# Two attentions in one kernel: in the middle batches the query projection moves ahead of the first attention's scores

## The chip, the cores and the metric

The kernel runs on one Trainium2 chip, on all eight of its cores. Each core computes four of the 32 batches and no core speaks to another. The metric is the device time of the slowest core in microseconds (us). An execution here is short, so the start of the program and the last batch are a large part of it.

The engines are named as the profile names them: PE is the matrix engine (TensorE), DVE is VectorE, ACT is ScalarE, POOL is GpSimd, and SP issues the DMAs. Each engine runs its own list of instructions in the order in which it is written. Engines meet only in semaphores, and an instruction whose semaphore has not come holds up everything behind it on its own engine.

## The reference

Only what is computed matters here. `x` is (32, 128, 320), `ctx_768` is (32, 128, 192). There are 8 heads of 40 numbers each; the last 4 rows of the context are set apart as `ca`.

```python
enc, ca = ctx[:, :124, :], ctx[:, 124:, :]
query, keyt, valt = x @ Wq, enc @ Wk, enc @ Wv
hs = _mha(query, keyt, valt)                      # attention A
ca_q1 = jnp.einsum('btc,th->bch', ca, Wq_ca)[:, indices, :]
ca_hs1 = _mha(ca_q1, x, x)                        # attention B
ca_q2, ca_k2, ca_v2 = ca_hs1 @ Wq, ca @ Wk_ca, ca @ Wv_ca
ca_hs2 = _mha(ca_q2, ca_k2, ca_v2)                # attention C
out = (hs + ca_hs2) @ Wout + b_out + x
```

## The kernel before

**Stages.** Three attentions run for each batch b. A is the plain one: scores (`scores_A`, 16 matmul records into `s_bank`), a maximum and a subtraction on DVE (`max_A`, `shift_A`), a transpose on PE (`transpose_scores_A`), the exponentials on ACT (`exp_A`, which writes `pA` and `p_hi`), a residue `p_lo` on POOL, and 40 small matmuls into `a_bank` (`apply_probs_A`), which belong to the batch before. B needs a maximum that is taken from a first set of scores (`scores_B`, `max_B`), turned into rows that PE transposes (`transpose_maxima`, into `b_bank`), added on DVE (`fill_queries`, `c_full`), and then scores are computed again, already shifted (`shifted_scores_B`, into `t_bank`). Its exponentials (`exp_B`) feed `apply_probs_B`. C is small: `scores_C`, then a chain of short DVE steps (`weigh_shares_C`, `add_shares_C`, `max_C`, `shift_C`, ... `normalise_C`).

**The query projection.** `project_queries(b + 1)` makes the queries of the next batch in the bank `r0`: 8 matmuls of 352 columns (L473, L474, L476). That bank is shared: the values of batch b stand in it first, so its first matmul waits for `v_copied`, that is for `copy_values(b)` on ACT. What it makes is split into parts by a small chain over ACT and DVE (`high_key_parts`, `key_residue`, `middle_key_parts`, `low_key_part`, `place_key_parts`), and only then can `transpose_queries(b + 1)` run.

**Splits.** Matrices are kept as a rounded part and a rest, so that products keep their precision. The rest is made by DVE or POOL. Among these is `low_weights(m.wout, ...)`, made once, in batch 0, from `wout`; `values_through_wout()` on PE waits for it (`wout_split`).

**Order.** All is written out by hand, for each engine a list. The loop over b runs from 0 to 2; batch 3 has its own list behind it. Batch 0 has extras: `last_rows(0 and 1)`, `mask_last_rows` and `round_v2` (keys and values of C for all four batches), `keys_behind_wq`, `project_keys(1, 0)`, `values_through_wout` on PE, and on DVE `stack_queries(1)`, four instructions that prepare the rows of B for batches 1 to 3. `transpose_maxima(b)` waits for `max_split`, and from batch 1 on for `weighted`, which `weigh_shares_C(b - 1)` gives, since both use `b_bank`.

**Ahead of `copy_values(0)` on ACT** stand, in this order, `round_x(1)`, `round_context(1)` (waits for the second load of the context) and two copies of `wout`.

Of the kernel before, what the change touches and what calls it, by code (L numbers as in the profile page):

```python
# [21 lines left out]
B_ALL, S, H, CAD, T, HEADS = 32, 128, 320, 192, 4, 8  # L22
# [7 lines left out]
NX, NC = 3, 2  # L30
# [271 lines left out]
def xattn_kernel(nc, x, xT, cT, c_rows, caT, wq, wk, wv, wkca, wvca, wqT, wout, bias, const, out, vw_parts):  # L302
# [3 lines left out]
    with ctx:  # L306
        m = tensors(nc, ctx)
# [159 lines left out]
        def _(pe):  # L467
# [159 lines left out]
            def scores_A(b, slots):  # L627

                pe.wait_ge(s.qT_copied, b + 1)
                pe.wait_ge(s.k_copied, 2 * (b // 2) + 2)  # L630
                at = (b % 2) * S
                for ch in range(PAIRS):
                    for u in slots:
                        if ch == 0:
                            pe.wait_ge(s.maxB_made, 2 * b + u + 1)
                        last = mm(m.s_bank[u][:, ch * SE:(ch + 1) * SE], m.qT[slot_rows(u), b % 2, ch, :],  # L636
                                  m.kT[slot_rows(u), b // 2, ch, at:at + SE], start=True, stop=True)
                        if ch == PAIRS - 1:
                            last.then_inc(s.sA_made, 1)
# [84 lines left out]
            for b in range(B - 1):  # L724
                scores_B(b)
                if b == 0:
                    last_rows(0, m.wkca, m.a_bank)
                project_values(b)
                if b > 0:
                    apply_probs_A(b - 1, 0)  # L730
                    apply_probs_A(b - 1, 1)
                scores_A(b, range(2))
                transpose_maxima(b)
                if b == 0:
                    last_rows(1, m.wvca, m.r1)
                    shifted_scores_B(b)
                    keys_behind_wq()
                project_queries(b + 1, range(0, 1))
                if b > 0:
                    shifted_scores_B(b)  # L740
                project_queries(b + 1, range(1, NX))
                if b > 0:
                    transpose_hs(b - 1)
                    transpose_probs_C(b - 1)
                transpose_scores_A(b, 0)
                if b == 0:
                    pe.wait_ge(s.kv2_masked, 2 * NX)
                    project_keys(1, 0, m.r1)
                apply_probs_B(b)
                transpose_queries(b + 1)  # L750
                transpose_scores_A(b, 1)
                if b == 0:
                    values_through_wout()
                else:
                    put_out_high(b - 1)
                    put_out_low(b - 1)
                    put_out_C(b - 1)
                scores_C(b)
                if b == 1:
                    pe.wait_ge(s.y_added, 1)  # L760
                    project_keys(1, 1, m.r1)
# [29 lines left out]
        def _(act):  # L791
# [129 lines left out]
            for b in range(B - 1):  # L921
                copy_values(b)
                if b > 0:
                    exp_C(b - 1)
                else:
                    round_v2()
                middle_values(b)
                if b == 0:
                    exp_B(0, 0)
                    exp_B(0, 1)  # L930
# [8 lines left out]
                middle_key_parts(b + 1)  # L939
                copy_q(b + 1)  # L940
                place_key_parts(b + 1)
                if b > 0:
# [29 lines left out]
        def _(dve):  # L972
# [226 lines left out]
            for b in range(B - 1):  # L1199
                before = b > 0  # L1200

                if before:
                    weigh_shares_C(b - 1)
                max_B(b, 1)
                if before:
                    add_shares_C(b - 1)
                    max_C(b - 1)
                high_maxima(b)
                if before:
                    shift_C(b - 1)  # L1210
                    sums_A(b - 1)
                low_maxima(b)
                if before:
                    normalise_A(b - 1)
                    add_probs_C(b - 1)
                if b == 0:
                    mask_last_rows(0, m.a_bank, m.k2blk)
                if before:
                    fill_queries(b)
                max_A(b, 0)  # L1220
                if before:
                    invert_sums_C(b - 1)
                else:
                    fill_queries(b)
                shift_A(b, 0)
                if before:
                    normalise_C(b - 1)
                if before:
                    key_residue(b + 1)
                max_A(b, 1)  # L1230
                if before:
                    low_key_part(b + 1)
                shift_A(b, 1)
                if b == 0:
                    mask_last_rows(1, m.r1, m.v2blk)
# [5 lines left out]
                    low_v2()  # L1241
                    key_residue(b + 1)
                    low_weights(m.wout, m.wout_h, m.wout_l, NX, s.wout_rounded, s.wout_split, slice(SLOT, 128))
                    low_key_part(b + 1)
                if before:
                    low_hs(b - 1)
                    low_probs_C(b - 1)
                stack_keys(b + 1)
                if before:
                    add_residual(b - 1)  # L1250
                else:
                    dve.wait_ge(s.vw_rounded, 1)
                    v.tensor_tensor(m.vw_l[:, :], m.a_bank[:, 0:H], m.vw_h[:, :], ALU.subtract).then_inc(s.vw_split, 1)
                sums_C(b)
                max_B(b + 1, 0)

# [119 lines left out]
```

## Time and profile before

| what | value |
|---|---|
| median of the runs | 74.98 us (74.93 to 75.58) |
| profiled execution, its own time | 74.45 us |
| span of its slowest core (core 1) | 72.6 us |
| the other cores' spans | 71.3 to 72.4 us |
| PE busy | 64.2 us, 88% of the span, 620 matmul records |
| DVE busy | 50.8 us, 70% |
| ACT busy | 41.2 us, 57% |
| POOL busy | 26.9 us, 37% |
| chain that ended last | PE 55%, DVE 21%, DMA 10%, issue 4%, SP queue 3%, ACT 2% |

The time lies 1.85 us above the span, which is what the profile does not see of an execution. Busy shares are averages over stages with different limits: in the first third of the span loads and splits of weights set the pace, in the middle the four engines work side by side, and behind it comes the last batch, which nothing overlaps. The records of PE overlap, since matmuls are pipelined; the time from one start to the next start is what a matmul costs in a row of them. All times below are of core 1 and count from the start of its span, unless another core is named.

### The profile page before, as it was taken

What the parts mean: (1) busy time and instruction counts of PE and PEld (TensorE: products, weight loads), DVE (VectorE), ACT (ScalarE), POOL (GpSimd) and SP (SyncE); (2) the same over time, 40 slices, a digit from 0 to 9 for tenths busy, and PEclk for the clock granted to TensorE, in tenths of its full rate; (3) what the DMA queues carried; (4) which work ended last, traced back from release to release, by engine and by line L of the source; (5) the groups of instructions that cost most, each with busy time, mean ns of one, the idle gap of its engine ahead of it and who ended that gap; (6) DMA issues with size and microseconds to landing.
All of it is one profiled execution on the core that took longest, in us unless ns stands there. A gap on an engine that the chain in (4) does not pass through costs nothing.

```text
span 72.6 us, 1731 instructions; the slowest of 8 cores (71.3 to 72.6 us)
## 1 busy us (share of the span) xinstructions
PE 64.2 (88%) x620; PEld 53.6 (74%) x620; DVE 50.8 (70%) x142; ACT 41.2 (57%) x97; POOL 26.9 (37%) x47
## 2 busy tenths in 40 slices
PE   4978636999999999899999999999999998996940
PEld 1325216998899998798977998978997996893720
DVE  3063249375769998409999833999957899799950
ACT  5252448535093858997359973439990477823100
POOL 5995000000647210288490476354066466000000
PEclk9999999999999999999999999999999999999996
DMA  0968999999982000005162002000003000000023
GB/s 5 234 143 260 286 240 241 259 288 295 384 320 78 5 0 0 0 0 179 29 170 86 0 0 99 0 0 0 0 0 98 6 0 0 0 9 0 0 74 107
DMA packets 4608, 7.07 MB, mean 97 GB/s; under 512 B 840, under 2 KB 3016, under 8 KB 4600
## 3 DMA queue, kind: packets, MB, share of 16 engines
q1 hardware_dynamic: 4600, 6.96, 33.4%
q8 instruction: 5, 0.08, 0.5%
q14 instruction: 3, 0.02, 0.2%
HBM read 5.98 MB, written 0.98 MB: 96 GB/s over the span
## 4 chain that ended last, share of the span: by engine, by line
PE 55%; DVE 21%; DMA 10%; issue 4%; SPq 3%; ACT 2%; DVEq 0%
DMA wk<-in_wk 10%; PE s_bank L636 6%; PE r L473 5%; PE t_bank L645 4%; PE r L537 4%; DVE maxA L1047 4%; PE a_bank L661 4%; PE b_bank L614 3%; PE r L474 3%; PE b_bank L606 3%; DVE shift L1080 3%; PE a_bank L548 2%; PE s_bank L575 2%; SPq L340 2%; PE r L476 2%
## 5 line engine op out<-in xcount | busy, mean ns | idle before, releaser
L445 POOL TENSOR_TENSOR p_lo<-pA,p_hi 124x512 f16<-124x512 f32 x6 | 7.0, 1165 | 11.6 <-ACT p_hi L856 10.6
L1047 DVE TENSOR_REDUCE maxB<-s_bank 128x4 f32<-128x512 f32 x8 | 5.3, 679 | 2.2 <-PE s_bank L575 2.1
L419 POOL TENSOR_TENSOR x_l<-xT,x_h 128x256 fp32r<-128x256 f32 x3 | 2.2, 732 | 11.8 <-ACT x_h L793 11.6
L1047 DVE TENSOR_REDUCE maxA<-s_bank 128x4 f32<-128x496 f32 x8 | 5.3, 664 | 1.0 <-PE s_bank L636 1.0
L636 PE MATMUL s_bank<-kT,qT 64*128 64x124 f32 x64 | 5.7, 284 | 0.0
L848 ACT ACTIVATE pB<-t_bank 128x512 f32<-128x512 f32 x8 | 4.3, 592 | 2.0 <-PE t_bank L593 2.0
L1080 DVE TENSOR_TENSOR shift<-s_bank,maxA 128x496 f32<-128x496 f32 x8 | 5.4, 670 | 0.0
L645 PE MATMUL t_bank<-ident,shift 128*124 128x128 f32 x32 | 4.9, 276 | 0.3 <-DVE shift L1080 0.3
L636 PEld LDWEIGHTS s_bank<-kT,qT 64*128 64x128 f32 x64 | 4.8, 187 | 0.3 <-issue 0.2
L1025 DVE SCALAR_TENSOR_TENSOR m_st<-r,const 128x512 bf16<-128x512 f32 x4 | 3.0, 751 | 2.9 <-PE r L537 2.8
L853 ACT ACTIVATE pA<-t_bank 124x512 f32<-124x512 f32 x8 | 4.7, 592 | 0.3 <-PE t_bank L645 0.3
L856 ACT ACTIVATE p_hi<-t_bank 124x512 f16<-124x512 f32 x8 | 4.8, 597 | 0.0
L432 POOL TENSOR_TENSOR v_lo<-v_res,v_mid 124x320 bf16<-124x320 f32 x4 | 3.1, 772 | 3.9 <-ACT v_mid L793 3.9
L711 PE MATMUL s_bank<-warm 128*128 128x512 bf16 x8 | 3.6, 631 | 1.0 <-DVE warm L974 1.0
L429 POOL TENSOR_TENSOR v_res<-v_nat,v_hi 124x320 f32<-124x320 f32 x4 | 3.1, 769 | 3.7 <-ACT v_nat L793 3.6
L661 PE MATMUL a_bank<-v_hi,p_hi 124*128 124x41 bf16 x32 | 4.4, 182 | 0.0
L606 PE MATMUL b_bank<-pB,x 128*64 128x128 f32 x64 | 4.4, 278 | 0.0
L661 PE MATMUL a_bank<-v_mid,p_lo 124*128 124x41 bf16 x32 | 4.4, 181 | 0.0
L661 PE MATMUL a_bank<-v_hi,p_lo 124*128 124x41 bf16 x32 | 4.4, 180 | 0.0
L661 PE MATMUL a_bank<-v_lo,p_hi 124*128 124x41 bf16 x32 | 4.4, 180 | 0.0
L661 PE MATMUL a_bank<-v_mid,p_hi 124*128 124x41 bf16 x32 | 4.4, 180 | 0.0
L645 PEld LDWEIGHTS t_bank<-ident,shift 128*124 128x124 f32 x32 | 3.6, 139 | 0.6 <-DVE shift L1080 0.5
(192 smaller groups left out, 214.7 us busy)
## 6 DMA issues: line engine op xcount, KB each, us to landing
x<-in_x SPq DMA_DIRECT2D x4, 256.0 KB, 9.6
xT<-in_xT SPq DMA_DIRECT2D x4, 192.0 KB, 8.3
out<-y SPq DMA_DIRECT2D x4, 160.0 KB, 1.9
wq<-in_wq SPq DMA_DIRECT2D x3, 176.0 KB, 4.3
cT<-in_cT SPq DMA_DIRECT2D x2, 256.0 KB, 7.8
wqT<-in_wqT SPq DMA_DIRECT2D x1, 512.0 KB, 7.2
wout<-in_wout SPq DMA_DIRECT2D x1, 480.0 KB, 9.4
vw<-vw_parts SPq DMA_DIRECT2D x3, 160.0 KB, 3.1
```

Source lines behind the costliest of these rows:

```text
L445: g.tensor_tensor(m.p_lo[0:SE, u, :, :], m.pA[0:SE, u, :, :], m.p_hi[0:SE, u, :, :], ALU.subtract).then_inc(s.p_split, 1)
L473: mm(dst, act_h(k), w_h[:, k, :], start=(k == 0), stop=False)
L606: last = mm(m.b_bank[slot_rows(u), ch * S:(ch + 1) * S], m.x[:, b, 2 * ch + u, :], m.pB[:, u, ch, :], start=True, stop=True)
L636: last = mm(m.s_bank[u][:, ch * SE:(ch + 1) * SE], m.qT[slot_rows(u), b % 2, ch, :], m.kT[slot_rows(u), b // 2, ch, at:at + SE], start=Tru ...
L645: last = nc.tensor.transpose(m.t_bank[u][0:SE, ch * S:(ch + 1) * S], m.shift[:, u, ch, :], m.ident[:, :])
L661: last = mm(m.a_bank[:, h * (D + 1):(h + 1) * (D + 1)], p[0:SE, u, ch, :], val[0:SE, b % 2, h, :], start=(n == 0), stop=(n == len(pairs) - 1))
L711: mm(m.s_bank[0][:, :], m.warm[:, :], m.warm[:, 0:1].to_broadcast([128, 512]), start=True, stop=True)
L848: nc.scalar.activation(m.pB[:, u, :, :], blocks(m.t_bank[u], S, PAIRS), ACT.Exp).then_inc(s.expB_made, 1)
L853: nc.scalar.activation(m.pA[0:SE, u, :, :], blocks(m.t_bank[u], SE, PAIRS), ACT.Exp).then_inc(s.expA_made, 1)
L856: nc.scalar.activation(m.p_hi[0:SE, u, :, :], blocks(m.t_bank[u], SE, PAIRS), ACT.Exp).then_inc(s.p_hi_made, 1)
L1047: v.tensor_reduce(dst, scores, AX.X, ALU.max).then_inc(sem, 1)
L1080: v.tensor_tensor(m.shift[:, u, :, :], scores_of_A(u), over(m.maxA[:, u, :], SE), ALU.subtract).then_inc(s.shifted, 1)
```

## The change

Nothing is added and nothing removed; instructions change places in the loop over batches 0 to 2, on PE, ACT and DVE. On PE `transpose_maxima(b)` and the whole of `project_queries(b + 1)` stand ahead of `scores_A(b)`, `shifted_scores_B(b)` and then `transpose_queries(b + 1)` behind it. On ACT the parts of the queries are made ahead of `exp_B`, and `copy_queries` ahead of the second `exp_A`. On DVE both maxima of B and their split come first, and the parts of the queries ahead of `max_A`. In batch 0 DVE now has the maxima of A and all that follows them behind the parts of the queries.

```diff
                     apply_probs_A(b - 1, 1)
+                else:
+                    last_rows(1, m.wvca, m.r1)
+                transpose_maxima(b)
+                project_queries(b + 1, range(NX))
                 scores_A(b, range(2))
-                transpose_maxima(b)
+                shifted_scores_B(b)
                 if b == 0:
-                    last_rows(1, m.wvca, m.r1)
-                    shifted_scores_B(b)
                     keys_behind_wq()
-                project_queries(b + 1, range(0, 1))
-                if b > 0:
-                    shifted_scores_B(b)
-                project_queries(b + 1, range(1, NX))
+                transpose_queries(b + 1)
...
                 apply_probs_B(b)
-                transpose_queries(b + 1)
                 transpose_scores_A(b, 1)
...
-                if b > 0:
-                    exp_B(b, 0)
-                    exp_B(b, 1)
-                high_key_parts(b + 1)
+                middle_key_parts(b + 1)
+                copy_q(b + 1)
+                place_key_parts(b + 1)
+                exp_B(b, 0)
+                exp_B(b, 1)
...
                 exp_A(b, 0)
                 copy_out_B(b)
+                copy_queries(b + 1)
                 exp_A(b, 1)
-                copy_queries(b + 1)
...
+                max_B(b, 1)
+                high_maxima(b)
+                low_maxima(b)
                 if before:
                     weigh_shares_C(b - 1)
-                max_B(b, 1)
```

The first place is PE in batch 0, a piece of the difference that begins behind `project_values(0)`. L548 is `last_rows(1)`, L582 `transpose_maxima`, L473 to L476 `project_queries(1)`, L636 `scores_A(0)`.

```order
+L548 MATMUL r<-caT,wvca 128x16 x6
+L582 MATMUL b_bank<-ident_bf,max_parts 128x128 [waits max_split]
+L473 MATMUL r<-wq_h,x_h 128x352 [waits v_copied,x_split,x_low]
+L474 MATMUL r<-wq_l,x_h 128x352
+L476 MATMUL r<-wq_h,x_l 128x352
+L473 MATMUL r<-wq_h,x_h 128x352
+L474 MATMUL r<-wq_l,x_h 128x352
+L476 MATMUL r<-wq_h,x_l 128x352
+L473 MATMUL r<-wq_h,x_h 128x352
+L474 MATMUL r<-wq_l,x_h 128x352
 L636 MATMUL s_bank<-kT,qT 128x124 [waits maxB_made,k_copied,qT_copied]
 L636 MATMUL s_bank<-kT,qT 128x124 [waits maxB_made]
```

The eight matmuls of the projection, the first of which waits for `v_copied`, stood behind `keys_behind_wq`; they now stand ahead of all of `scores_A(0)`, `shifted_scores_B(0)` and `keys_behind_wq`.

The second place is DVE in batch 0. Before, with the maxima and subtractions of A (`maxA`, `shift`) already nine and more rows back, this stood around the splitting of `wout`:

```order
L1007 CAST c_mid<-c_res 128x384 [waits c_step]
L1009 SCALAR_TENSOR_TENSOR c_st<-c_mid,const,c_res 128x384 [waits c_step]
L1179 TENSOR_TENSOR v_l<-v2blk,v_h 128x256 [waits v2_rounded]
L1181 TENSOR_TENSOR v_h<-v2blk,v_h 64x128
L1014 TENSOR_TENSOR m_res<-r,m_parts 128x32 [waits m_hi_made]
L1187 SCALAR_TENSOR_TENSOR wout_l<-wout,wout_h 128x640 [waits wout_rounded]
L1187 SCALAR_TENSOR_TENSOR wout_l<-wout,wout_h 64x320 [waits wout_rounded]
```

And now, in the changed kernel:

```order
L1012 TENSOR_TENSOR m_parts<-m_res,m_parts 128x8x4 [waits m_mid_made]
L1040 TENSOR_REDUCE maxA<-s_bank 128x4 [waits sA_made]
L1073 TENSOR_TENSOR shift<-s_bank,maxA 128x496 [waits maxA_made]
L1040 TENSOR_REDUCE maxA<-s_bank 128x4 [waits sA_made]
L1073 TENSOR_TENSOR shift<-s_bank,maxA 128x496 [waits maxA_made]
L1224 COPY g<-const 128x32 [waits g_zeroed]
L995 CAST c_hi<-c_raw 128x384 [waits const_loaded,c_loaded]
L997 SCALAR_TENSOR_TENSOR c_res<-c_hi,const,c_raw 128x384 [waits c_step]
L1000 CAST c_mid<-c_res 128x384 [waits c_step]
L1002 SCALAR_TENSOR_TENSOR c_st<-c_mid,const,c_res 128x384 [waits c_step]
L1018 SCALAR_TENSOR_TENSOR m_st<-r,const 128x512 [waits qT_made]
L1180 SCALAR_TENSOR_TENSOR wout_l<-wout,wout_h 128x640 [waits wout_rounded]
```

The splitting of `wout` is now behind the maxima and subtractions of A, all of `stack_queries(1)` and `stack_keys(1)` (`m_st`), and `stack_keys` has moved ahead of it.

The third place is DVE at the start of batch 1. Before:

```order
L1047 TENSOR_REDUCE maxB<-s_bank 128x4 [waits sB_made]
L1119 TENSOR_TENSOR shares<-b_bank,recB 128x256 [waits recB_made]
L1047 TENSOR_REDUCE maxB<-s_bank 128x4 [waits sB_made]
L1124 TENSOR_REDUCE s<-shares 128x32 [waits weighted]
L1129 TENSOR_REDUCE max<-s 128x8 [waits s3_made]
L1059 CAST max_parts<-maxB 128x2x4 [waits maxT_made,maxB_made]
```

And in the changed kernel:

```order
L1040 TENSOR_REDUCE maxB<-s_bank 128x4 [waits sB_made] x2
L1052 CAST max_parts<-maxB 128x2x4 [waits maxT_made,maxB_made]
L1056 TENSOR_TENSOR max_parts<-maxB,max_parts 128x2x4 [waits max_hi_made]
L1112 TENSOR_TENSOR shares<-b_bank,recB 128x256 [waits recB_made]
L1117 TENSOR_REDUCE s<-shares 128x32 [waits weighted]
L1122 TENSOR_REDUCE max<-s 128x8 [waits s3_made]
```

The parts of the maxima (`max_parts`) come four rows earlier, and `shares`, which gives `weighted`, comes behind them.

## Rows read from the trace of the kernel before

**Rows 1.** Busy time by stage, core 1: from-to, length, PE, PEld, DVE, ACT, POOL.

```profile
16.80:32.46 15.66, 15.38 (x143) 14.27 (x143) 11.15 (x27) 10.69 (x25) 5.96 (x8) 1.00 0.33 115
32.46:44.34 11.88, 11.88 (x140) 10.41 (x141) 9.40 (x28) 8.35 (x22) 7.27 (x9) 1.00 0.29 85
44.34:54.99 10.65, 10.65 (x130) 9.26 (x129) 8.87 (x25) 7.55 (x19) 4.50 (x6) 1.00 0.01 2
```

**Rows 2.** The chain that ended last, core 1: start, length, what.

```profile
15.06 0.21 PE t_bank L527
...
28.94 0.37 ACT q_nat L793
...
43.38 0.12 PE r L527
```

**Rows 3.** ACT in order of time, core 1: start, length, what.

```profile
20.08 0.63 ACT L793 ACTIVATE c_h<-cT 128x512 fp32r<-128x512 f32 x1 [2.17 <-DMA cT<-in_cT]
...
21.92 0.42 ACT L793 ACTIVATE v_nat<-r 124x320 f32<-124x320 f32 x1
```

**Rows 4.** PE in order of time, batch 0, core 1.

```profile
19.38 1.16 PE L636 MATMUL s_bank<-kT,qT 64*128 64x124 f32 x16
...
20.54 1.46 PE L548 MATMUL r<-caT,wvca 96*128 96x16 f32 x12
...
22.27 2.94 PE L559 MATMUL b_bank<-k2blk,wqT 128*128 128x128 f32 x24
...
30.27 0.40 PE L473 MATMUL a_bank<-wout_h,v_h 128*128 128x320 f32 x1
...
32.46 0.39 PE L575 MATMUL s_bank<-m_st,c_st 64*128 64x512 bf16 x2
```

**Rows 5.** DVE in order of time, batch 0, core 1.

```profile
21.94 0.66 DVE L1047 TENSOR_REDUCE maxA<-s_bank 128x4 f32<-128x496 f32 x1
...
22.64 0.67 DVE L1080 TENSOR_TENSOR shift<-s_bank,maxA 128x496 f32<-128x496 f32 x1
...
23.91 0.35 DVE L1002 CAST c_hi<-c_raw 128x384 bf16<-128x384 f32 x1
...
26.47 0.42 DVE L1179 TENSOR_TENSOR v_l<-v2blk,v_h 128x256 fp32r<-128x256 f32 x1
...
27.35 1.34 DVE L1187 SCALAR_TENSOR_TENSOR wout_l<-wout,wout_h 128x640 fp32r<-128x640 f32 x2
```

**Rows 6.** PE in order of time, batch 1, core 1.

```profile
35.84 0.23 PE L582 MATMUL b_bank<-ident_bf,max_parts 128*128 128x128 bf16 x1
35.94 0.40 PE L473 MATMUL r<-wq_h,x_h 128*128 128x352 f32 x1
...
36.62 0.41 PE L593 MATMUL t_bank<-c_full,m_st 64*128 64x128 bf16 x8
36.96 0.43 PE L473 MATMUL r<-wq_h,x_h 128*128 128x352 f32 x1
...
37.87 0.49 PE L674 MATMUL r<-ident,hs 128*128 128x128 f32 x3
```

**Rows 7.** DVE in order of time, start of batch 3, core 1.

```profile
55.42 1.29 DVE L1047 TENSOR_REDUCE maxB<-s_bank 128x4 f32<-128x512 f32 x2
56.74 0.17 DVE L1059 CAST max_parts<-maxB 128x8 bf16<-128x8 f32 x1
56.82 0.41 DVE L1119 TENSOR_TENSOR shares<-b_bank,recB 128x256 f32<-128x256 f32 x1
```

**Rows 8.** ACT in order of time, batch 1, core 1.

```profile
38.07 0.25 ACT L793 ACTIVATE m_parts<-r 128x96 bf16<-128x96 f32 x1
...
39.29 0.36 ACT L793 ACTIVATE q_nat<-m_parts 128x192 f32<-128x192 bf16 x1
```

**Rows 9.** Core 2: a stretch's busy times (behind POOL the clock), and PE in time.

```profile
8.00:9.00 1.00, 0.77 (x2) 0.50 (x2) 0.52 (x1) 0.61 (x2) 0.00 (x0) 0.50 0.94 291
...
8.23 0.66 PE L498 MATMUL r<-wq_h,x_h 128*128 128x352 f32 x1 [0.57 <-ACT wq_h L793]
```

More of the change, by code:

```diff
@@ L924, in _ @@
                     exp_C(b - 1)
-                else:
+                middle_values(b)
+                high_key_parts(b + 1)
+                if b == 0:
                     round_v2()
[L927 to L930, printed above, removed]
-                if b > 0:
-                    exp_B(b, 0)
-                    exp_B(b, 1)
-                high_key_parts(b + 1)
+                middle_key_parts(b + 1)
[3 more added lines that the diff above has]
+                exp_B(b, 1)
                 if b == 0:
@@ L938, in _ @@
                     round_hs(b - 1)
[L939 to L942, printed above, removed]
                     copy_probs_C(b - 1)
@@ L1200, in _ @@
                 before = b > 0
+                max_B(b, 1)
+                high_maxima(b)
+                low_maxima(b)
                 if before:
                     weigh_shares_C(b - 1)
-                max_B(b, 1)
-                if before:
                     add_shares_C(b - 1)
                     max_C(b - 1)
-                high_maxima(b)
-                if before:
+                    fill_queries(b)
+                    sums_A(b - 1)
                     shift_C(b - 1)
-                    sums_A(b - 1)
-                low_maxima(b)
-                if before:
                     normalise_A(b - 1)
                     add_probs_C(b - 1)
-                if b == 0:
+                    invert_sums_C(b - 1)
+                    key_residue(b + 1)
+                    normalise_C(b - 1)
+                    low_key_part(b + 1)
+                else:
                     mask_last_rows(0, m.a_bank, m.k2blk)
-                if before:
                     fill_queries(b)
+                    mask_last_rows(1, m.r1, m.v2blk)
+                    key_residue(b + 1)
+                    low_v2()
+                    low_key_part(b + 1)
                 max_A(b, 0)
[L1221 to L1224, printed above, removed]
                 shift_A(b, 0)
[L1226 to L1229, printed above, removed]
                 max_A(b, 1)
-                if before:
-                    low_key_part(b + 1)
                 shift_A(b, 1)
                 if b == 0:
-                    mask_last_rows(1, m.r1, m.v2blk)
                     dve.wait_ge(s.g_zeroed, 1)
@@ L1240, in _ @@
                     stack_queries(1)
-                    low_v2()
-                    key_residue(b + 1)
+                    stack_keys(b + 1)
                     low_weights(m.wout, m.wout_h, m.wout_l, NX, s.wout_rounded, s.wout_split, slice(SLOT, 128))
-                    low_key_part(b + 1)
-                if before:
+                    dve.wait_ge(s.vw_rounded, 1)
+                    v.tensor_tensor(m.vw_l[:, :], m.a_bank[:, 0:H], m.vw_h[:, :], ALU.subtract).then_inc(s.vw_split, 1)
+                else:
                     low_hs(b - 1)
                     low_probs_C(b - 1)
-                stack_keys(b + 1)
-                if before:
+                    stack_keys(b + 1)
                     add_residual(b - 1)
-                else:
-                    dve.wait_ge(s.vw_rounded, 1)
-                    v.tensor_tensor(m.vw_l[:, :], m.a_bank[:, 0:H], m.vw_h[:, :], ALU.subtract).then_inc(s.vw_split, 1)
                 sums_C(b)
```

## The prediction

> **What bounds the kernel now.** I read first the busy times by stage [rows 1]. The stage of batch 0 (from `scores_B(0)` to `scores_B(1)`) takes 15.66 us and PE is busy for 15.38 of them; batches 1 and 2 take 11.88 and 10.65 us and PE has no hole in them at all. DVE is busy for 11.15, 9.40 and 8.87 us of the same stretches. So in these 38 us the end is set by PE's list, and every hole that a new order makes in it is paid in full, unless the order saves matmul time. The chain that ended last says the same with one exception: in batch 0 it runs for a while over DVE and ACT, up to the copy of the queries' parts at 28.94 [rows 2], for which PE waits only 0.3 us. Thus DVE is almost as late as PE there. The last batch (17.6 us) has an order of its own which the change leaves alone; I take it as it is, its start apart.
>
> The next view is each engine in order of time around the instructions that move.
>
> **Batch 0, the first hole.** The first matmul of `project_queries(1)` needs `v_copied`. On ACT that copy ends at 21.92 + 0.42 = 22.34 [rows 3]. It can't come sooner: ahead of it in ACT's list stands `c_h<-cT` at 20.08, which had to wait for its DMA, and behind that two copies of `wout` and one of the values. Before, PE reached the projection only behind `keys_behind_wq`, which began at 22.27 and lasted 2.94 [rows 4], so the wait cost nothing. Its cover was `scores_A`, `last_rows(1)` and `keys_behind_wq`. Now PE comes from the values at 19.38 (the start of `scores_A` before), does `last_rows(1)` in 1.46 [rows 4] and `transpose_maxima` in 0.10 (35.84 to 35.94 [rows 6]), and stands at 20.9 with nothing else allowed. It goes on at 22.4: a **hole of 1.5 us**. I am sure of this one, since it is only places in lists and one DMA's landing.
>
> **Batch 0, the second hole.** The projection in one piece: before it was 3 matmuls in 0.68 and 5 in 0.91, 1.59 together [rows 6], with one restart after the bf16 matmuls between them, worth 0.1 to 0.2; I take 1.4. It ends at 23.8. `scores_A(0)` takes 1.1 (1.16 with its tail [rows 4]) and ends at 24.9; before it had ended at 20.5. DVE's maximum of A waits for this and for the queries' parts ahead of it. Those took from 38.07 to 39.29 on ACT and DVE in batch 1 [rows 8], 1.2 us; with `round_v2` now in between I take 1.5, from 23.9 to 25.4. Then on DVE: two pairs of maximum and subtraction, the first from 21.94 to 23.31 [rows 5], 1.37, the second just as long, less an overlap of 0.1: 28.05. The four instructions of `stack_queries(1)` took 26.47 - 23.91 = 2.56 [rows 5]; with the small copy ahead of them they end at 30.7. `stack_keys(1)` is as wide as a subtraction, 0.65: 31.3. The splitting of `wout` takes 1.34 [rows 5]: 32.65. Only then may `values_through_wout` start. Before it started at 30.27 [rows 4], and the splitting had been over at 28.7. PE's own work up to there is unchanged: 30.27, plus the first hole of 1.5, less the 0.3 that it no longer waits for the queries' copy, is 31.5. The **second hole is 1.15 us**. From `values_through_wout` to the next batch's start PE needs 32.46 - 30.27 = 2.19 [rows 4], so batch 1 starts at 34.85, **2.4 us late**. What else waits? ACT's `place_g` waits for `keys_behind_wq`, which ends at about 28.0, and its second `exp_A` now stands behind `copy_queries`, which waits for DVE's 31.3; `p_lo` on POOL is then ready at about 34.7, before it is needed.
>
> **The clock in batch 0.** Core 2's row shows that the granted clock was at 0.50, the lower level of 1.2 GHz, from 8 to 9 us, although PE was idle for only 0.57 us just before the matmul at 8.23 [rows 9]. The same kind of matmul then costs twice as much: 0.21 against 0.12 for 256 columns [rows 2]. Short matmuls of 16 columns (`last_rows(1)`) followed by the first hole are emptier than what stood there. I count on a fall. It is paid only where DVE waits: `scores_A(0)` at half speed takes 1.1 more, and since DVE is busy until 25.4 anyway, about 0.6 of this reaches the end of the `wout` splitting. The slower `keys_behind_wq` goes into the second hole. The Trainium skill, in "TensorE: Matmul & The Clock Gate", section "HAM oscillation — how this bites in real kernels", asks only that idle gaps between bursts stay below a length that no hole here reaches. By that rule the clock holds and the 0.6 falls away; the row of core 2 speaks against it.
>
> **Batches 1 and 2.** Count from the start of `scores_B(b)`. `apply_probs_A` ends at 2.27: `transpose_maxima(1)` began at 35.84 [rows 6], `scores_A(1)` ahead of it took 1.1, and 34.74 - 32.46 [rows 4] is 2.27 or 2.28. Then:
> - `transpose_maxima` now follows at once, and it needs `max_split` and `weighted`. In batch 3, where DVE does both maxima in a row, these end 1.7 us after the start of `scores_B` (0.43 + 1.29) and the rounding takes 0.17 [rows 7]; the residue, a second small step that must wait for it, brings 2.05, and `shares` with 0.41 [rows 7] brings 2.5. PE waits **0.25 to 0.3**. Before, `scores_A` lay over this.
> - The projection in one piece goes 2.65 to 4.0, `scores_A` to 5.1, `shifted_scores_B` (0.34, 36.62 to 36.96 [rows 6]) to 5.45. Against before this saves two switches between bf16 and fp32 matmuls, about 0.1 each: **-0.2**.
> - `transpose_queries` needs the chain of the parts: from 4.2 on, 38.07 to 39.29 plus 0.36 [rows 8] is 1.58, less what `round_hs` took in between and no longer does: 5.65. PE waits **0.2**. Before, `apply_probs_B` and two transposes stood between.
> - DVE starts A's maxima at 5.2 and ends the second subtraction at 7.8, `low_hs` at 8.5; PE comes to `put_out_high` at 8.6. No hole, but 0.1 of margin. ACT's `copy_queries` now waits for `stack_keys` (9.5) with the second `exp_A` behind it, 1.5 later than before; POOL's `p_lo` ends at 12.35 and is needed at 12.6.
>
> The sum is +0.3 for each, **+0.6 for both**. The bounds are -0.2 each (no wait shows) and +0.6 each (`low_hs` and `p_lo` late).
>
> **The sum.** 2.4 + 0.6 + 0.6 = 3.6 us on the profiled execution's 74.45 us (72.6 span and 1.85 around it), thus 78.05. The median of the runs is 0.53 us above that execution, so I forecast 74.98 + 3.6 = **78.6 us**. A measurement of this kernel can hardly tell less than 1% (0.75 us) from no change.
>
> **Rivals.**
> - *The clock holds.* Then 3.0 instead of 3.6: 78.0 us. For it: ahead of the hole and behind it PE is busy without a break [rows 1]. Chance 0.3.
> - *The middle batches repay.* The switches saved are all that is left there and DVE delivers in time: 2.4 + 0.6 - 0.4 = 2.6, or 2.0 with the clock held: 77.0 to 77.6. Chance 0.12.
> - *The new lists lock into each other.* `p_lo` comes late from POOL, because the second `exp_A` waits for `copy_queries`, and each of two batches loses another 0.5 to 0.8: 79.6 to 80.2. It decides when p_lo ends 0.25 us later than I reckon. Chance 0.08.
> - *Faster.* For this PE must lose nothing in batch 0. The mechanism: the projection of 1.4 us and the long way of the queries' parts are over before DVE's big maxima, so PE never waits for q in any batch, and saves 0.3 in batch 0 and 0.2 in each of three: 74.98 - 0.9 = 74.1. It needs the first hole to vanish, which happens only if `v_nat` ends by 20.9, that is if the context's DMA lands 1.4 us sooner. No core's order of loads changes. Chance 0.03.
> - *No change that can be measured.* The first hole is eaten by a DVE chain that was late anyway: the chain does pass over DVE and ACT until 28.94 [rows 2]. But this needs DVE's work to keep its place, and it is the DVE work that moves back by 4 us. Chance 0.03.
>
> The forecast itself has 0.44. The range of 8 in 10 goes from 76.9 (both holes, nothing else, the middle repaid) to 80.1 (the lock). Faster by over 1%: 0.03; within 1%: 0.03; slower by over 1%: 0.94.
>
> **What the changed profile would show.** The first hole: PE idle ahead of the `wq` matmuls of batch 0, released by ACT's `v_nat`, about 1.5 us. The second: PE idle ahead of the `wout` matmuls into `a_bank`, released by DVE `wout_l`, about 1.1. `scores_B(1)` at about 35 to 35.5 in place of 32.46. Clock: matmuls of `scores_A(0)` twice as far apart, and a granted clock of 0.5 for a few us behind 21. Middle batches: small waits ahead of `transpose_maxima` (for DVE `shares`) and `transpose_queries` (for ACT `q_nat`), and stages of 12.1 and 10.9 in place of 11.88 and 10.65. The last batch should again take 17.6. I am wrong if `v_nat` ends before PE gets there, if the splitting of `wout` is over before 31.5, or if the middle batches are shorter than before.

## The result, and the profile after

| | before | after |
|---|---|---|
| median of the timed executions | 74.96 us (74.55 to 75.58) | 80.28 us (80.18 to 80.35) |
| ratio, 95% interval | | 1.070 [1.063, 1.078] |
| profiled execution | 74.45 us | 80.35 us |
| span of its slowest core | 72.6 us | 78.5 us |
| `scores_B(0)` starts, core 1 | 16.80 | 17.16 |

The change costs 5.3 us. Forecast were 3.6, and 80.28 lies 0.2 us above the range. Ratios here and below leave out executions in which one die of four cores ran over 1% longer than the other at a lower clock, or which took over 1.5% more than the fastest of the kernel; e4 and e15 keep one of four each and get no ratio. The stages of core 1, which answer to [rows 1]:

```profile
17.16:37.36 20.20, 17.92 (x143) 16.41 (x143) 11.84 (x28) 11.42 (x25) 6.92 (x8) 0.83 0.23 80
37.36:49.75 12.39, 11.78 (x140) 10.42 (x140) 10.00 (x28) 8.29 (x21) 5.60 (x7) 1.00 0.29 81
49.75:60.95 11.20, 10.61 (x132) 9.28 (x131) 9.44 (x25) 7.70 (x19) 5.06 (x7) 1.00 0.01 2
60.95:78.50 17.55, 13.73 (x171) 11.27 (x170) 13.79 (x39) 6.87 (x17) 4.39 (x5) 1.00 0.09 30
```

Batch 0 is 4.54 us longer, batches 1 and 2 are 0.51 and 0.55, the last is unchanged, and the start is 0.36 later. That is 5.9 us between the two profiled executions, where the medians lie 5.3 apart. Over the eight cores batch 0 takes 19.07 to 21.50, against 15.65 to 15.73 before. In batch 0 the granted clock is 0.83 in place of 1.00. PE in batch 0, in order of time, answers to [rows 4]:

```profile
19.67 1.70 PE L548 MATMUL r<-caT,wvca 96*128 96x16 f32 x12
21.20 0.27 PE L582 MATMUL b_bank<-ident_bf,max_parts 128*128 128x128 bf16 x1
22.87 0.63 PE L473 MATMUL r<-wq_h,x_h 128*128 128x352 f32 x1 [1.40 <-ACT v_nat L791]
...
25.49 2.07 PE L636 MATMUL s_bank<-kT,qT 64*128 64x124 f32 x16
27.35 0.44 PE L593 MATMUL t_bank<-c_full,m_st 64*128 64x128 bf16 x8
27.72 2.50 PE L559 MATMUL b_bank<-k2blk,wqT 128*128 128x128 f32 x20
...
35.18 0.39 PE L473 MATMUL a_bank<-wout_h,v_h 128*128 128x320 f32 x1 [0.88 <-issue]
```

The first hole is 1.40, released by `v_nat`; the second, 0.88, stands where it was forecast. On the other cores the first hole is between 1.32 and 2.90, except on core 6, which reached its slow matmuls late and had none:

```profile
21.91 0.63 PE L473 MATMUL r<-wq_h,x_h 128*128 128x352 f32 x1
```

But on core 1 from 22.87 to 27.35 the projection and `scores_A(0)` take 4.48 us. At full clock, in batch 1, the same two take 2.4 (below, 40.09 to 42.53). Around them core 1's windows show (behind POOL the granted clock):

```profile
20.00:21.00 1.00, 1.00 (x10) 1.00 (x10) 0.00 (x0) 0.54 (x2) 0.00 (x0) 0.81 1.04 352
21.00:23.00 2.00, 0.60 (x4) 0.45 (x4) 0.88 (x4) 1.73 (x5) 1.58 (x3) 0.50 0.21 78
23.00:25.00 2.00, 2.00 (x7) 2.00 (x8) 0.00 (x0) 0.47 (x1) 1.42 (x2) 0.50 0.07 23
25.00:27.00 2.00, 2.00 (x16) 1.62 (x17) 0.87 (x3) 1.13 (x4) 0.01 (x1) 0.50 0.00 0
27.00:29.00 2.00, 2.00 (x25) 1.84 (x24) 1.60 (x5) 1.45 (x3) 0.00 (x0) 0.89 0.00 0
```

From 21 to 27 the clock is at 0.50, the level of 1.2 GHz, though PE is busy without a break behind 23. The fall is at 20.6, ahead of the hole and inside `last_rows(1)`, and the rise at 27.45. All eight cores have such a fall, between 19.9 and 21.9; on cores 0, 4 and 5 it came 1.5 to 2.1 us into the hole, on core 6 (20.5) there was no hole. On DVE and POOL, against [rows 5]:

```profile
25.88 0.19 DVE L1007 TENSOR_TENSOR m_res<-r,m_parts 128x32 f32<-128x32 f32 x1 [3.48 <-ACT m_parts L791]
...
27.59 0.68 DVE L1040 TENSOR_REDUCE maxA<-s_bank 128x4 f32<-128x496 f32 x1 [0.34 <-PE s_bank L636]
...
30.27 0.35 DVE L995 CAST c_hi<-c_raw 128x384 bf16<-128x384 f32 x1
...
32.90 2.18 DVE L1180 SCALAR_TENSOR_TENSOR wout_l<-wout,wout_h 128x640 fp32r<-128x640 f32 x2
```

```profile
33.19 1.54 POOL L445 TENSOR_TENSOR p_lo<-pA,p_hi 124x512 f16<-124x512 f32 x1 [8.18 <-ACT p_hi L854]
```

The first maximum of A comes at 27.59 in place of the 25.4 of the forecast (25.8 with the later start). The split of `wout` takes 2.18 where it took 1.34; POOL's `p_lo` runs beside it now. In batches 1 and 2, against [rows 6]:

```profile
39.96 0.22 PE L582 MATMUL b_bank<-ident_bf,max_parts 128*128 128x128 bf16 x1 [0.27 <-DVE shares L1112]
40.09 0.40 PE L473 MATMUL r<-wq_h,x_h 128*128 128x352 f32 x1
...
42.53 0.40 PE L593 MATMUL t_bank<-c_full,m_st 64*128 64x128 bf16 x8
43.28 0.63 PE L537 MATMUL r<-ident,q_nat 128*128 128x128 f32 x4 [0.35 <-ACT q_nat L791]
...
52.35 0.22 PE L582 MATMUL b_bank<-ident_bf,max_parts 128*128 128x128 bf16 x1 [0.27 <-DVE shares L1112]
...
55.67 0.63 PE L537 MATMUL r<-ident,q_nat 128*128 128x128 f32 x4 [0.32 <-ACT q_nat L791]
```

Both small waits are there in both batches, 0.27 and about 0.33. That is 0.6, and the stages grew by 0.51 and 0.55: little was saved beside them.

### The profile page after: what moved, and what is told of

Read it like the earlier page. It is cut to its first block, busy times and chain, and to the rows that moved or that the text cites. A ratio compares the mean times of both kernels' runs of the same rounds, so it can differ in the third digit from the quotient of the medians.

```text
span 78.5 us, 1731 instructions; the slowest of 8 cores (76.7 to 78.5 us)
## 1 busy us (share of the span) xinstructions
PE 67.0 (85%) x620; PEld 55.8 (71%) x620; DVE 52.7 (67%) x142; ACT 42.2 (54%) x97; POOL 27.2 (35%) x47
## 4 chain that ended last, share of the span: by engine, by line
PE 41%; DVE 17%; DMA 13%; SPq 11%; ACT 8%; issue 7%
DMA cT<-in_cT 13%; PE t_bank L645 5%; PE s_bank L636 4%; PE b_bank L606 4%; PE b_bank L559 4%; PE b_bank L614 3%; DVE s L1117 2%; PE r L473 2%; PE r L537 2%; SPq L350 2%; DVE maxB L1040 2%; DVE maxA L1040 2%; SPq L340 2%; DVE shift L1073 2%; PE r L474 1%
## 5 line engine op out<-in xcount | busy, mean ns | idle before, releaser
L636 PE MATMUL s_bank<-kT,qT 64*128 64x124 f32 x64 | 6.6, 322 | 0.0
L636 PEld LDWEIGHTS s_bank<-kT,qT 64*128 64x128 f32 x64 | 5.7, 222 | 0.9 <-issue 0.8
L473 PE MATMUL r<-wq_h,x_h 128*128 128x352 f32 x9 | 3.7, 413 | 1.4 <-ACT v_nat L791 1.4
## 6 DMA issues: line engine op xcount, KB each, us to landing
x<-in_x SPq DMA_DIRECT2D x4, 256.0 KB, 10.7
```

Of the source, the lines that this page charges most:

```text
L473: mm(dst, act_h(k), w_h[:, k, :], start=(k == 0), stop=False)
```

## The experiments

In each, the time is a median, and the median of the kernel before, measured beside it, stands in brackets. "Batch 0" and so on are the stages of the profiled execution, from one `scores_B` to the next.

**e1 and e2: the change in its two halves.** e1 has the old order in batch 0 and the new one in 1 and 2, on all engines; e2 the reverse.

```diff
 for b in range(B - 1):
+    if b == 0:      # e1: the lists of before; e2: those of after
+        ...
+    else:           # e1: the lists of after; e2: those of before
+        ...
```

> Batch 0 keeps the old order on PE, ACT and DVE; batches 1 and 2 have the new one. Theory (each middle batch pays for itself: PE waits 0.3 us for DVE's shares and 0.35 us for ACT's q_nat): stages of 12.4 and 11.2 us as in the changed kernel, batch 0 back at 15.7, 76.0 us in all. Rival (the middle batches are late only because batch 0 hands over ACT and POOL work late): stages of 11.9 and 10.7 us, 75.0 us in all.

> Batch 0 has the new order, batches 1 and 2 the old one. Theory: batch 0 as in the changed kernel (about 20.3 us over the cores), stages of 11.9 and 10.7 us behind it, 79.3 us in all, and with the run of the middle batches alone the two losses add up to the whole. Rival (hand-over): middle stages still about 0.5 us longer each, 80.3 us.

e1: 76.08 us [74.59], 1.021 [1.013, 1.029]. e2: 79.03 us [74.59], 1.061 [1.054, 1.068]. Stages of e1, core 3, and of e2, core 4:

```profile
15.50:31.15 15.65, 15.38 (x144) 14.27 (x144) 11.36 (x28) 10.76 (x26) 5.94 (x8) 1.00 0.39 133
31.15:43.70 12.55, 11.76 (x141) 10.40 (x141) 10.11 (x28) 8.69 (x22) 6.18 (x8) 1.00 0.26 80
43.70:54.88 11.18, 10.58 (x132) 9.26 (x131) 9.43 (x25) 7.70 (x19) 5.07 (x7) 1.00 0.01 3
```

```profile
16.67:36.70 20.03, 16.98 (x143) 15.56 (x143) 12.12 (x29) 11.41 (x26) 7.10 (x8) 0.91 0.26 89
36.70:48.56 11.86, 11.86 (x140) 10.41 (x139) 9.44 (x28) 7.96 (x21) 6.68 (x8) 1.00 0.30 85
```

1.5 + 4.4 = 5.9 against 5.3 for both. By the ratios that is 8.2% against 7.0%, about as far apart as their intervals allow: the halves add up and neither makes the other dearer. The middle order costs 0.67 + 0.53 = 1.2 us by the stages with a batch 0 that is untouched.

**e3 and e9: wide matmuls without a use.** e3 puts seven of 512 columns into the first hole. e9 puts five into it and five ahead of `last_rows(1)`:

```diff
+                    pe.wait_ge(s.k_copied, 2)
+                    for _ in range(5):
+                        mm(m.t_bank[0][:, :], m.warm[:, :], m.warm[:, 0:1].to_broadcast([128, 512]), start=True, stop=True)
                     last_rows(1, m.wvca, m.r1)
                 transpose_maxima(b)
+                if b == 0:
+                    for _ in range(5):
+                        mm(...)
                 project_queries(b + 1, range(NX))
```

> The changed kernel, with seven bf16 matmuls of 512 columns on PE in the hole between transpose_maxima(0) and project_queries(1), 1.5 us at the full clock; their result is overwritten and used by nobody. Theory (the low clock, not only the hole, makes batch 0 late, and work in the hole keeps or brings back the clock earlier): query projection and scores_A(0) in 2.6 us in place of 4.5, and 1.0 to 1.9 us less in all, 78.4 to 79.3 us. Rival (DVE's late list sets the end of batch 0 whatever the clock): DVE's list moves little, 80.0 to 80.5 us.

> The changed kernel with five bf16 matmuls of 512 columns ahead of last_rows(1) and five behind transpose_maxima(0), all in time that PE would spend waiting for v_nat; their result is used by nobody. Theory (the clock falls since last_rows(0), last_rows(1) and the hole lie together; a fall costs 1.1 to 1.8 us from v_nat to the start of batch 1): the clock holds on nearly all cores, v_nat to scores_B(1) in 13.0 us, 79.0 us in all. Rival (DVE's list sets the pace whatever the clock): 14.5 us and 80.3 us.

e3: 80.35 us [74.59], 1.079 [1.070, 1.087], no gain; its expectation missed. Work in the hole alone came too late for four cores, whose clock fell between 19.2 and 20.6; on another it fell at 24.5; three kept it. Those three show what a fall costs. From the end of `v_nat` to the start of batch 1 the changed kernel takes 14.1 to 14.8 us on its eight cores, and these three, whose lists are the same behind that point and whose filling was over by then, take 13.02 to 13.05. Core 1 of e3, then core 1 of the changed kernel:

```profile
21.42:34.47 13.05, 11.56 (x111) 10.68 (x112) 8.54 (x17) 8.04 (x18) 3.91 (x5) 1.00 0.03 10
```

```profile
22.73:37.36 14.63, 13.61 (x110) 12.52 (x111) 8.64 (x17) 8.14 (x18) 4.30 (x5) 0.84 0.01 4
```

e9: 79.29 us [74.74], 1.059 [1.055, 1.064]; no core has a fall in batch 0. Against after (1.070) that is 0.8 us less by the ratios, 1.0 by the medians, its own filling included. From the end of `v_nat` four of its cores take 13.03 to 13.06 too. Its batch 0 lies between 18.80 and 19.58; core 3:

```profile
17.11:35.91 18.80, 17.48 (x153) 15.22 (x154) 11.74 (x28) 11.31 (x25) 6.52 (x8) 1.00 0.26 91
```

**e4: the values' copies ahead of ACT's waiting `c_h`.**

```diff
             round_x(1)
+            copy_values(0)
             round_context(1)
...
-                copy_values(b)
+                if b > 0:
+                    copy_values(b)
```

> The changed kernel, with ACT's copy of the values of batch 0 ahead of the rounding of the second context and of the two copies of wout. Theory (the first hole goes, the clock holds with it, the second hole at the splitting of wout stays, 1.1 to 1.5 us): 77.0 us. Rival (the clock falls anyway, since last_rows is what lets it fall): only the hole of 1.4 us goes, 78.9 us.

81.16 us (79.35 to 81.78) [74.59], slower than either number expected. The first hole is gone, but DVE stands as long as before, here on core 1:

```profile
25.18 0.19 DVE L1009 TENSOR_TENSOR m_res<-r,m_parts 128x32 f32<-128x32 f32 x1 [3.56 <-ACT m_parts L791]
```

```profile
PE a_bank L473 <- issue: 2.7, 1, 2.7
```

ACT's `v_mid` waits for POOL, whose list has the same context's DMA ahead of it. So on five cores the time came back as one hole of 2.6 to 2.7 ahead of the `wout` matmuls, and on three of these the clock fell there, at 31.7 to 32.7; on two of them batch 1 then took 14.2. On the three other cores the clock fell between 19.1 and 21.2, without a first hole.

**e5, e6, e7: the split of `wout` early.** e5 moves it on DVE ahead of `key_residue(1)`; e6 moves `stack_queries(1)` there too; e7 is e4 with e5.

```diff
                     mask_last_rows(1, m.r1, m.v2blk)
+                    low_weights(m.wout, m.wout_h, m.wout_l, NX, ...)
                     key_residue(b + 1)
```

> The changed kernel, with the splitting of wout on DVE put ahead of key_residue(1), into the 3.5 us in which DVE's list stands still there. Theory (the second hole is DVE's list alone): no hole ahead of values_through_wout, 0.9 to 1.3 us less, 79.2 us. Rival (PE's own list is late after the hole and the slow clock, so little is won): 79.9 us or more.

> As e5, and stack_queries(1) put ahead of key_residue(1) too, so that 3.9 us of DVE work lie in a stretch of 3.5 us. Theory (DVE's idle stretch is free room): batch 0 as in e5 or 0.2 us shorter, 79.0 us. Rival (the queries' parts, now 0.5 to 0.8 us later, hold up transpose_queries and the maxima of A): 79.7 us.

> The changed kernel with both: ACT copies the values of batch 0 first (as e4), DVE splits wout ahead of key_residue(1) (as e5). Theory (e4 won nothing because DVE's list stood at key_residue and brought wout as late as before, which made one hole of 2.6 us; with wout ahead of that point neither hole is left and the clock holds): batch 0 in 16.9 us, 77.2 us in all. Rival (the way of the queries' parts over POOL and ACT holds batch 0 up anyway): 18.5 us for batch 0 and 78.8 us.

e5: 80.31 us [74.72], 1.076 [1.071, 1.082], a miss. The second hole is gone, DVE on core 5 then still waits 2.30 at `m_res`, and the median stays. In that execution `v_nat` ended at 22.2 to 23.4, the context's DMA having landed late, and the clock fell on all eight; behind `v_nat` the way to batch 1 took 13.0 to 14.3, shorter than in the changed kernel. Whether late data ate the gain in the other three executions too is not shown. e6: 80.15 us [74.72], 1.072 [1.068, 1.076], a miss in the same way. e7: 79.16 us [74.72], 1.055 [1.050, 1.061], between its rival and the changed kernel. Six of its batches 0 took 16.1 to 17.2, but batch 1 then 13.9 to 14.0, and 15.4 on the one whose clock fell at 37.9; on core 3 PE waits there 0.98 for `shares` and 0.66 for `vw_l`, both from DVE. On the other two cores the clock fell at 28.0 and 29.1 and batch 0 took 18.9 and 19.2. What was saved in one place was lost in the next.

**e10 and e13: the data early.** SP issues the loads of the second context and of `wout` ahead of those of x and `wqT`; e10 in the changed kernel, e13 in the one before.

```diff
+            sp.dma_start(m.cT[:, 1, :, :], cT[1]).then_inc(s.cT_loaded[1], 16)
+            sp.dma_start(m.wout[:, :, :], wout).then_inc(s.wout_loaded, 16)
             ...
-            sp.dma_start(m.wout[:, :, :], wout).then_inc(s.wout_loaded, 16)
-            sp.dma_start(m.cT[:, 1, :, :], cT[1]).then_inc(s.cT_loaded[1], 16)
```

> The changed kernel with SP's loads of the second context and of wout ahead of those of x and wqT. Theory (all of batch 0 hangs on ACT's v_nat, which waits in ACT's list for the second context's landing): v_nat ends 1.0 to 1.5 us sooner, the first hole is under 0.6 us, the clock falls on few cores, 78.0 us. Rival (the loads share one bandwidth, so something else lands later and is waited for): 80 us.

> The kernel before, with the loads of the second context and of wout as early as in e10; nothing else is changed. Mine: the old order has no wait on v_copied that the end sees, so the loads change nothing: 74.7 us within 0.4, batch 0 at 15.65, and all of e10's gain over the changed kernel (1.5 us in the median, more on six cores) is the new order's own dependence on that landing. Rival: the loads help whatever the order (the chain of the kernel before passes over ACT in batch 0 until 28.94), and then it is 0.3 to 0.9 faster and e10 has to be compared with that.

e10: 78.77 us [74.74], 1.050 [1.044, 1.056]; e13: 74.50 us [74.44], 1.000 [0.997, 1.003]. The old order gains nothing from early data, the new one 1.5 us: the wait is its own. Cores 1 and 2 of e10 start batch 0 within 0.02 us of each other, with `v_nat` over at 19.94 and 20.01. Their stages of batch 0, and 20 to 22 us, core 1 first:

```profile
16.49:33.18 16.69, 15.34 (x143) 14.20 (x143) 11.71 (x28) 11.20 (x25) 6.53 (x8) 1.00 0.37 113
...
20.00:22.00 2.00, 2.00 (x17) 1.78 (x18) 0.88 (x4) 0.47 (x2) 1.42 (x2) 1.00 0.92 326
```

```profile
16.51:34.74 18.23, 18.23 (x145) 16.96 (x144) 10.75 (x28) 11.11 (x25) 5.75 (x8) 0.81 0.32 95
...
20.00:22.00 2.00, 2.00 (x11) 2.00 (x11) 0.88 (x4) 0.47 (x2) 1.43 (x2) 0.51 0.81 280
```

Six cores took 16.7 to 16.9. On cores 2 and 3 the clock fell at 20.1, while the row of 16-column matmuls ran (19.05 to 20.70 on core 2), and they took 18.2 and 18.9 and set the time. On core 2 PE had no hole at all (18.23 busy of 18.23). So the fall doesn't need the hole, and costs 1.5 to 2.2 us there. The second hole is 1.32 to 1.35 on the six cores that kept the clock.

**e14: e10 with five wide matmuls ahead of `last_rows(1)`. e15: e10 with `last_rows(1)` back behind `scores_A`.**

```diff
                 else:                            # e14
+                    pe.wait_ge(s.k_copied, 2)
+                    for _ in range(5):
+                        mm(...)
                     last_rows(1, m.wvca, m.r1)
```

```diff
-                else:                            # e15
-                    last_rows(1, m.wvca, m.r1)
                 transpose_maxima(b)
                 project_queries(b + 1, range(NX))
                 scores_A(b, range(2))
+                if b == 0:
+                    last_rows(1, m.wvca, m.r1)
```

> The changed kernel with the early loads of e10, and five matmuls of 512 columns without a use ahead of last_rows(1); they cost about 5 x 0.21 = 1.1 us. In e10 the clock fell on cores 2 and 3 at 20.1, with no hole on PE, and batch 0 took 18.2 and 18.9 there in place of 16.7. Mine: the clock is what is left of the miss. With wide matmuls in the stretch it holds on all eight, batch 0 takes 17.2 to 17.8 everywhere and the time is set by those: 76.8 to 77.8, about 1 us under e10. Rival: cores 2 and 3 are late for another reason (their data), the clock falls with the waiting; then those two still take 18.5 to 19.5, the others 17.8, and the time is 79.0 to 80.0.

> The changed kernel with the early loads of e10, and last_rows(1) on PE back behind scores_A of batch 0, where it stood before. The projection then follows the values' matmuls at once; v_nat ends 0.6 to 1 us after PE gets there, and DVE's mask_last_rows(1), with key_residue(1) behind it, comes 2 us later, so batch 0 is longer than in e10 (17.5 to 18.5) whatever the clock does. If the row of 16-column matmuls ahead of the projection is what the clock falls at, no core shows a fall between 19 and 22. If a short hole is enough, or a core's phase, one to three cores or more fall there again.

e14: 77.61 us [74.44], 1.043 [1.038, 1.047]; no fall, batch 0 takes 17.8 to 18.0 on all eight. The filling costs 17.77 - 16.69 = 1.08 there; and still the kernel is 0.6 us faster than e10 by the ratios (1.043 against 1.050, whose intervals just overlap). So the clock cost e10 about 0.6 + 1.1 = 1.7 us, an estimate, by way of its slowest cores. e15: 82.32 us [74.44]. With a hole of 0.88 and the 16-column row moved away, four of eight still fell between 19.6 and 20.8, and batch 0 took 21.2 to 22.6 on them against 19.5 on three that kept the clock; on the eighth it fell at 32.4. So neither the row in that place nor the hole is what every fall needs.

**e8 and e12: the middle batches mended.** Both have the old batch 0 and `transpose_hs` and `transpose_probs_C` ahead of `transpose_queries`. On DVE e8 has `weigh_shares_C` ahead of the maxima of batches 1, 2 and 3, e12 only of batch 2.

```diff
+                    transpose_hs(b - 1)
+                    transpose_probs_C(b - 1)
                     transpose_queries(b + 1)
-                    transpose_hs(b - 1)
-                    transpose_probs_C(b - 1)
```

> As e1 (new order in batches 1 and 2 alone), with DVE's weigh_shares_C(b - 1) put behind sums_C, where DVE is idle, and on PE transpose_hs and transpose_probs_C ahead of transpose_queries. Theory (the 0.5 us of each middle batch are these two waits, and the saved switches remain as a gain): stages of 11.8 and 10.6 us, 74.7 us, the same as before. Rival (what is waited for only moves on to the transposed scores of A): stages of 12.3 and 11.0 us, 75.7 us.

> Old order in batch 0, new order in batches 1 and 2, with the transposes of hs and of C ahead of transpose_queries in both and weigh_shares_C behind sums_C for batch 2 alone. Theory (in e8 the shares ahead of the maxima held up batch 1, where DVE comes late from batch 0, and mended batch 2): stages of 12.2 and 10.7 us, 75.3 us; the switches saved on PE never pay for the waits. Rival (the saved switches show once the waits are gone): 74.4 us, faster than before.

e8: 76.07 us [74.72], 1.017 [1.012, 1.021], beyond its rival's 75.7; e12: 75.65 us [74.74], 1.012 [1.008, 1.015]. Batch 1 and 2 of e12, core 2:

```profile
32.15:44.73 12.58, 11.93 (x141) 10.44 (x141) 10.53 (x29) 8.63 (x22) 6.21 (x8) 1.00 0.30 81
44.73:55.47 10.74, 10.53 (x130) 9.21 (x131) 8.98 (x24) 7.64 (x19) 5.05 (x7) 1.00 0.00 0
```

Batch 2 comes back to within 0.1 of [rows 1], batch 1 doesn't (0.70 over). There PE still waits for `shares`, and 0.21 for `shift`:

```profile
34.92 0.22 PE L582 MATMUL b_bank<-ident_bf,max_parts 128*128 128x128 bf16 x1 [0.43 <-DVE shares L1185]
```

In e8 batch 2 takes 10.7 and batch 1 13.1, so `shares` ahead of its maxima cost batch 1 another 0.5. No form of the new middle order beat the old one.

**e11, e16, e17: how good batch 0 can get.** e11 is e10 with e5 and the mends of e12. e16 is the new batch 0 with early loads and early split, and the old batches 1 and 2; e17 adds two wide matmuls:

```diff
                     else:
+                        pe.wait_ge(s.k_copied, 2)
+                        for _ in range(2):
+                            mm(m.t_bank[0][:, :], m.warm[:, :], m.warm[:, 0:1].to_broadcast([128, 512]), start=True, stop=True)
                         last_rows(1, m.wvca, m.r1)
```

> As e10, with wout split ahead of key_residue(1) on DVE, with the transposes of hs and of C ahead of transpose_queries, and with weigh_shares_C behind sums_C for batch 2. Theory (all four causes mended: load, second hole, the two waits of the middle batches): batch 0 in 16.5 us, stages of 12.2 and 10.7, 76.0 us. Rival (late handover from batch 0 makes batch 1 13.9 us as in e7): 77.7 us.

> Batch 0 in the new order with the early loads and the early splitting of wout, batches 1 and 2 in the order of the kernel before. Mine: batch 0 takes 15.1 where the clock holds (as in e11), the middle batches 11.88 and 10.65, so such cores end in 71 to 72 us; two or so cores of eight have a fall and 16.9 to 18.2, and they set the time: 75.3 to 77.0, slower than before. Rival: the falls of e11 belong to its middle order or were rare, and the kernel is 0.3 to 0.6 us faster than before: 73.9 to 74.3.

> e16 with two matmuls of 512 columns without a use (0.43 us) ahead of last_rows(1). Mine: two are enough to keep the clock on all eight cores, batch 0 takes 15.5, and the time is within 0.3 of the kernel before (74.4): the new order's gain goes into the filling. Rival: two don't hold it, the clock falls on some cores, and the time is 75.5 to 77.

| | us | ratio | batch 0, clock held | with a fall |
|---|---|---|---|---|
| e11 | 77.77 [74.74] | 1.039 [1.032, 1.045] | 15.1 (6 cores) | 17.0, 18.2 |
| e16 | 76.15 [74.58] | 1.024 [1.017, 1.031] | 15.1 (5 cores) | 16.7, 18.2, 18.2 |
| e17 | 74.61 [74.58] | 1.001 [0.998, 1.004] | 15.6 to 15.8 (8) | none |

Batch 0 of e16 on core 3, on core 6, and of e17 on core 4:

```profile
16.69:31.80 15.11, 15.11 (x145) 14.18 (x144) 11.25 (x29) 11.02 (x25) 5.89 (x8) 1.00 0.34 107
```

```profile
16.18:34.38 18.20, 18.20 (x144) 16.97 (x144) 11.27 (x28) 11.11 (x25) 6.07 (x8) 0.81 0.31 91
```

```profile
16.05:31.62 15.57, 15.50 (x145) 14.38 (x146) 11.50 (x30) 11.25 (x26) 6.13 (x8) 1.00 0.38 120
```

With both waits gone the new order does batch 0 in 15.1 us, 0.55 less than before, where the clock holds; the early split of `wout` is worth 1.6 of this (16.69 in e10, 15.10 in e11 and e16). On the three cores of e16 with a fall PE is as free of holes and takes up to 3.1 us more. e11 came out at 77.77 where 76.0 was expected; its two cores with a fall ended last. Two wide matmuls (0.47 us longer) kept the clock on all eight in this execution, and they use up the gain: e17 is level with the kernel before, 74.24 to 74.89 in ten executions. None was faster.

## Why the prediction was wrong in its size

It had the direction and the places of the losses. It missed by 80.28 - 78.6 = 1.7 us, and the measured shares, from different runs, are:

| term | forecast | measured |
|---|---|---|
| first hole, late data | 1.5 | 1.5 (after to e10) |
| second hole, the rest of the way | 0.9 | 1.0 (16.69 - 15.66, e10 and before) |
| clock | 0.6 | 0.8 (e9, its filling included) to 1.7 (e14) |
| batches 1 and 2 | 0.6 | 1.1 (stages of after), 1.2 (e1) |
| sum | 3.6 | 4.4 to 5.4, for 5.3 |

These are differences of whole kernels, so the first line may also hold some of the clock, which fell on fewer cores of e10. On core 1 alone, batch 0 grew by 4.5: 1.6 by the clock (14.63 against 13.05 behind `v_nat`), and the other 2.9 by the two holes and what hangs on them, for which 2.4 was forecast.

- **First hole**: 1.40 for 1.5 on core 1, with its releaser; over the cores it was none to 2.90. e4, e7 and e10 each took it out.
- **Second hole**: 0.88 for 1.15, at its place, though the row calls its releaser "issue": `wout_l` ended at 35.08, 0.10 ahead of the matmul. It is that small because PE's slow matmuls brought PE there later; where the clock held (e3, e9, e10, e14) it is 1.32 to 1.35. Its inside was off in two terms. The split of `wout` was taken at 1.34 and took 2.18, with `p_lo` beside it; the four instructions of `stack_queries(1)` were taken at 2.56 and took 2.05 (30.27 to 32.32), since `c_mid` fell from 0.95 to 0.36 once POOL's `v_lo` no longer ran beside it.
- **The clock: the step that failed.** "`scores_A(0)` at half speed takes 1.1 more, and since DVE is busy until 25.4 anyway, about 0.6 of this reaches the end" let only `scores_A` be slow. The projection ahead of it was slow too (22.87 to 25.49, 2.6 in place of 1.4), and on it hang both `scores_A` and the queries' parts which DVE was said to be busy with. So the cover was late with it: `maxA` started 1.8 us behind the forecast, start taken off, where 0.6 was priced, and 1.2 of the miss is here. The comparison behind `v_nat` says the same by another way: 1.6 on core 1 where 0.6 was priced, 1.0 to 1.8 over the cores. The rival of a clock that holds fell with it: it fell on eight of eight. By the rule of the Trainium skill ("TensorE: Matmul & The Clock Gate", section "HAM oscillation — how this bites in real kernels") gaps this short leave the clock alone. The runs disagree, on all eight cores here and on core 2 of e10 with PE busy throughout. That the fall itself was foreseen rested on one row of another core at 8 us, in a stretch of several gaps; which matmuls or gaps bring it on was not known, and is still open.
- **Batches 1 and 2**: 0.51 and 0.55 for 0.3 each. The waits were right (0.27 and 0.33 for 0.25 to 0.3 and 0.2); what was wrong is the credit of 0.2 for two saved switches between bf16 and fp32 matmuls, since the stages leave at most 0.05 to 0.1 for it. It lay inside the bounds of 0.6.
- **The last batch**: right, 17.55 for 17.6. The lock of the lists did not happen: e1 and e2 add up.
- **The rival *Faster***: it asked for `v_nat` to end by 20.9. In e10 it ended at 19.4 to 20.5, and the kernel was still 5% slower than before: the second hole, the middle batches and the clock each needed a cure of their own.
- **What wasn't in the sum**: `scores_B(0)` started 0.36 later on core 1, in a stretch that the change doesn't touch. That is scatter: over the cores it starts at 15.64 to 16.80 before and at 15.21 to 17.34 after. And the new order hangs on when a DMA lands. With the loads in their old order and `copy_values(0)` in its old place, `v_nat` ended between 21.2 and 23.8 over the cores and executions seen, and the slowest of eight sets the time. The old order didn't care (e13).

What stays open is why one core loses the clock and the next, in the same list and 0.02 us apart, keeps it. No run separates this. Why batch 1 stays 0.7 longer in e12 is known only as far as its two waits. Nor was the new batch 0 tried with useful wide matmuls in the place of the idle ones.

## What to carry to other kernels

When a clock fall is in the forecast, slow down every matmul in the stretch, those ahead of the cover as well, and only then ask what hides it. When a producer's copy stands behind a DMA wait in another engine's list, moving its consumer forward ties the kernel to the slowest landing on any core; the order of loads has to move with it (1.5 us here), and so has every other instruction which stood behind (the split of `wout`, 1.6 us in batch 0 of e10). An order that is 0.5 us shorter on most cores is no gain when the time is that of the slowest core and the clock falls on some of them, as on three of eight in e16.

## What the runs showed of the hardware

- **The clock.** In the profiled executions of the kernels with the old batch 0 (before, e1, e8, e12, e13) none of 40 cores had a fall in that stage. With the new one the counts of eight are: after 8, e2 8, e5 8, e6 8, e4 6, e3 5, e15 5, e7 3, e16 3, e10 2, e11 2; and with wide matmuls ahead of the 16-column row e9, e14 and e17 0. Each is one execution. On core 1 of after the fall (20.6) came ahead of the hole (from 21.5).
- **A gap in the clock's record.** On core 1 of before the granted clock reads 1.00 from 11 to 16 us, yet 256-column matmuls start 0.21 apart there and 0.11 to 0.12 apart at 43 us. On core 2 the same matmuls go from 0.21 to 0.12 apart at 14.73, just where its record puts the rise. So near the start a low stretch can be missing, and the spacing of equal matmuls is the check. The prediction's pair of 0.21 and 0.12 is from core 1 where no low level is recorded; the comparison holds all the same.
- **DVE and POOL beside each other.** The split of `wout` took 1.33 to 1.34 with POOL idle and 2.18 beside `p_lo`, whose own 1.16 became 1.54. `c_mid` took 0.95 beside `v_lo` and 0.36 with POOL idle, and in e4 `c_st` took 1.39 beside `p_lo` in place of 0.62. A subtraction (`shift`, 0.67) beside `v_res` took no longer. On core 2 of e10 the split took 1.33 from 30.60, and `p_lo` began only at 31.67.
